# Image 0's statistics and five parameter rows first, later bulk loads, and 5x5 padding and shifted copies dealt to two engines and two queues

## The chip, the core and the metric

The kernel runs on one core of one Trainium2 chip. The core has five engines that run side by side, each with its own instruction stream: TensorE (PE in the rows; PEld is its weight load), VectorE (DVE), ScalarE (ACT), GpSimd (POOL) and SyncE (SP). DMA transfers are issued from SP and from ACT, each with a queue of its own (q1 and q10 in the profile). The metric is the device time of one launch in microseconds (us).

## What is computed

The reference takes four images of 128 channels by 32 x 32 points and sends them through four layers. Cut to what the change touches, and to the order of the rest:

```python
x = L0_conv(x)                       # group norm (8 groups), q k v, softmax attention over 1024 points, 4 heads, x + proj
x = x + L1_conv(_gn(x))              # 5x5 window attention, see below
t = _to_tokens(x)
t = t + L2_attn(_ln_t(t))            # linear attention
t = t + L2_ffn(_ln_t(t))             # 8 batch-normed mixtures: W1, W2, Wo
t = t + L3_attn(_ln_t(t))            # global and local attention, fusion, feed-forward
t = t + L3_ffn(_ln_t(t))             # graph attention over 524288 edges chooses 2 of 4 experts
return _from_tokens(t, x)

def L1_conv(x):                      # patches: the 25 shifts of x, padded by 2 on each side
    p = extract_patches(x).reshape(N, 8, 16, 25, H, W)
    q = x.reshape(N, 8, 16, 1, H, W)
    att = softmax((p * q).sum(axis=2, keepdims=True), axis=3)
    return einsum('ndhw,od->nohw', (p * att).sum(axis=3).reshape(N, D, H, W), w_out) + b_out
```

## The kernel before

The kernel is one program of stages. Each stage is a block of instruction streams, one for each engine, and ends when all of its engines have ended. The order inside each stream is written out by hand, and engines wait for each other on semaphores.

**The opening** (`begin`) loads parameters and images, makes constants, and computes the first layer's q, k and v for image 0. ACT issues two weight loads (`PRESSING`), then 24 loads of parameter rows into `table`, then ten more weight loads into `raw`. SP issues image 0, then everything in the list `straight`: among it the three mixture weights `m1`, `m2`, `mo` (512 KB each), six `wide` and five `gat` rows that are broadcast to all 128 partitions, and the three other images. PE turns the first weights, then `table` (whose columns become `k.cols`), both with transposes that DVE carries off (L439). Then DVE runs `Opening.normalise`: statistics of image 0 (L907 to L909), an average over groups by PE (L923), a root by ACT (L928), and the normalised image (L919). PE multiplies it into q, k and v (L937, L940), ACT carries these off, and DVE splits q and k into three BF16 parts (L967, L970). SP stores the parts (`opened.store`, L975, 768 KB each for q and k), and SP and ACT read them back as `stacks`, six loads of 256 KB each (`start_stacks`, L600). Meanwhile PE turns the other 21 weight tiles once all `loaded` signals are in, DVE carries them off, prepares parameters (L455 to L475), and runs `make_bounds`.

**Images 0 to 3** then go through the same two steps, the first three in a loop. `dense_attention` starts when the stacks are in (L691). It also loads a share of the edge list (`es_raw`) from SP. `local_attention` then computes the 5x5 layer. By symmetry only 13 of the 25 shifts are multiplied (`mirrored`): the scores of the other 12 are shifted copies of the first. DVE makes 26 products (L1118), PE sums them into `ps`, DVE copies `ps` in two halves into the `padded` buffer (L1124), ACT copies them from there into `in_rows` (L1173), SP issues 12 shifted copies of `padded` into `moved` (L1103), and ACT copies `moved` into `in_rows_b` in two halves (L1184). PE turns `in_rows` (L1064) and `in_rows_b` (L1076) to tokens, and the softmax follows on DVE (L1146 onward) and ACT. For images 0 to 2 the `Opening` of the next image runs between these: its statistics on DVE after the padding, its root (L928) on ACT after `in_rows`, two of its products (L937) on PE and their carrying off by ACT (L163) ahead of `in_rows_b`. The next image's stacks are loaded during the rest of the stage.

Layers two to four follow. They are touched only where the mixture weights are used.

Of the kernel before, what the change touches and what calls it, by code (L numbers as in the profile page):

```python
# [9 lines left out]
ALU = mybir.AluOpType  # L10
# [3 lines left out]
P = 128  # L14
B, IMG = 4, 32
# [266 lines left out]
def begin(nc, k, w, parts, pad):  # L282

    with ExitStack() as c:
# [23 lines left out]
        for name in ("L0_conv_qkv_w", "L0_conv_proj_w", "L1_conv_w_out", "L3_attn_g_in_w", "L3_attn_g_out_w",  # L308
# [22 lines left out]
        images = [(k.x_cm[:, b], w["x"][b].rearrange("c h w -> c (h w)")) for b in range(B)]  # L331
        straight += images[1:]
        PRESSING = 2
        n_loads = len(straight) + len(sources) - PRESSING
# [3 lines left out]
        order = [0, None] + list(range(1, len(groups)))  # L338
# [11 lines left out]
        def _(pool):  # L350
# [6 lines left out]
            nc.gpsimd.memset(k.stacks[STACK:STACK + 3, 1, 0:3], 1.0).then_inc(v_cleared, 1)  # L357
            pool.wait_ge(v_cleared, 3)
# [3 lines left out]
            make_constants(nc, k, link, False)  # L362

        @block.sync
        def _(sp):
            sp.dma_start(*images[0]).then_inc(image_in, 16)
            for out, in_ in straight:
                sp.dma_start(out, in_).then_inc(loaded, 16)
            opened.store(sp)
            start_stacks(sp, k, 32, 0)  # L370
            sp.wait_ge(loaded, 16 * n_loads)

        @block.tensor
        def _(pe):
            def turn(i):
# [3 lines left out]
                for t, tile in enumerate([table[:]] if j is None else groups[j][0]):  # L379
                    last = nc.tensor.transpose(bank_of(i)[:, t * P:(t + 1) * P], tile, k.ident[:])  # L380
# [5 lines left out]
            pe.wait_ge(rows_in, 16 * len(rows))  # L386
# [8 lines left out]
        def carry_turned(i):  # L395
            j = order[i]
            out = k.cols[:].unsqueeze(1) if j is None else groups[j][1]
# [3 lines left out]
        def _(act):  # L401
            def load(i):
                first, source = sum(n_tiles[:i]), sources[i]
                return act.dma_start(raw[:, first:first + n_tiles[i], :].rearrange(
                    "p (r q) n -> p r q n", q=source.shape[1] // P), source.rearrange("(r p) (q n) -> p r q n", p=P, n=P))

            for i in range(PRESSING):
                load(i).then_inc(pressing_in, 16)
            act.wait_ge(cleared, 1)
            for r, a in rows:  # L410
                v = as_rows(a)
                act.dma_start(table[r:r + v.shape[0], :], v).then_inc(rows_in, 16)
            for i in range(PRESSING, len(sources)):
                load(i).then_inc(loaded, 16)
            act.wait_ge(made, FIRST_CONSTANTS)
            opened.root(act)
            act.wait_ge(off, 2)
            for j in range(2):
                v = C_MOE + E1 * (4 + 5 * j)
                nc.scalar.activation(k.bn[:, j, 0, :], k.cols[:, v:v + E1], ACT.Sqrt,  # L420
                                     bias=k.eps[:, 1:2]).then_inc(scaled, 1)
# [8 lines left out]
            opened.carry_off(act, 5)  # L430
            start_stacks(act, k, 32, 1)

        @block.vector
        def _(dve):
# [6 lines left out]
            nc.vector.memset(k.stacks[STACK:STACK + 3, 1, 3:8], 1.0)  # L441
# [4 lines left out]
            dve.wait_ge(image_in, 16)  # L446
            opened.normalise(dve, link)
            opened.subtract(dve, nc.vector)
# [4 lines left out]

            w_kv = k.w_kv[:].rearrange("p (g d) -> p g d", d=32)
# [12 lines left out]
            dve.wait_ge(scaled, 2)  # L467
# [8 lines left out]
            make_bounds(nc, k, dve, link, whole, listed)  # L476

# [112 lines left out]

def start_stacks(queue, k, hd, j):
# [18 lines left out]
def dense_attention(nc, k, hd, o_cm, bias, w_out, finish, beside=None):  # L610
# [3119 lines left out]
```

## Time and profile before

| what | us |
|---|---|
| median of 3 runs | 2399.32 (2396.82 to 2401.18) |
| the profiled execution | 2399.74 |
| its span, from the first to the last instruction | 2398.0 |
| opening, until the first score of image 0 | 58.2 |
| images 0 to 3, both layers | about 857 |
| layers two to four | about 1483 |

The span is what the rows below divide up; 1.7 us of the execution lie around it. Times in rows are counted from the start of the span. The name on the left of an arrow is what is written, on the right what is read.

### The profile page before, as it was taken

Reading aid. Unit: us, or ns where it says so; the run is one execution under the profiler, and the core shown is the slowest. Engines: PE = TensorE matmul, PEld = TensorE weight load, DVE = VectorE, ACT = ScalarE, POOL = GpSimd, SP = SyncE. Lnnn points to the kernel's source line nnn. Section 1 sums busy time; section 2 is a strip of 40 time slices with the busy share of each in tenths; the row PEclk is TensorE's granted clock in tenths of the full one; section 3 lists DMA queues with packets and bytes.
Section 4 is the critical chain, followed back from the end, with each engine's and each line's share of the span. In section 5 each row is a group of like instructions: output and inputs, shape, how many; then the busy total and the mean of one; then the engine's idle time right before and its main releaser. Section 6 shows DMA issues by size and latency. Waiting matters only on the chain. (4 is left out here: it accounts for less than half of the span.)

```text
span 2398.0 us, 27115 instructions
## 1 busy us (share of the span) xinstructions
PE 1912.5 (80%) x9142; PEld 901.9 (38%) x9142; DVE 1577.9 (66%) x3665; ACT 1042.2 (43%) x1734; POOL 699.6 (29%) x679
## 2 busy tenths in 40 slices
PE   2976987788589757679985888888887987997994
PEld 1322422332243223446653222322332232785663
DVE  4787777768676866645755576565566654573887
ACT  1433151234304214635541667656665655113664
POOL 3302700630161032014442213313224124024760
PEclk8987998889699878779996999998998997666997
DMA  7002200300030000021002101101101100003310
GB/s 200 1 21 56 48 2 25 80 18 21 13 91 1 21 8 1 1 85 36 5 17 79 42 18 40 43 16 34 52 17 27 29 3 7 11 2 109 12 9 36
DMA packets 54678, 79.88 MB, mean 33 GB/s; under 512 B 16865, under 2 KB 27736, under 8 KB 54305
## 3 DMA queue, kind: packets, MB, share of 16 engines
q1 hardware_dynamic: 44806, 69.14, 9.9%
q10 hardware_dynamic: 6426, 7.99, 1.6%
q0 software_dynamic: 3328, 1.28, 1.1%
q8 instruction: 62, 1.02, 0.2%
q14 instruction: 56, 0.45, 0.1%
HBM read 49.84 MB, written 24.68 MB: 31 GB/s over the span
## 5 line engine op out<-in xcount | busy, mean ns | idle before, releaser
L2475 DVE TENSOR_REDUCE f_half_max<-f_ring 128x1 f32<-128x512 f32 x512 | 334.0, 684 | 275.2 <-PE f_ring L2138 274.3
L2358 ACT ACTIVATE f_probs<-f_ST 128x512 f32<-128x512 f32 x512 | 293.0, 597 | 211.9 <-PE f_ST L2165 207.6
L2138 PE MATMUL f_ring<-f_stacks 96*128 96x512 bf16 x512 | 206.7, 404 | 52.9 <-DVE f_half_max L2475 25.8
L809 DVE TENSOR_REDUCE att_half_max<-att_ring 128x1 f32<-128x512 f32 x256 | 162.4, 684 | 85.9 <-PE att_ring L691 84.8
L2165 PE MATMUL f_ST<-f_stacks 99*128 99x512 bf16 x512 | 203.8, 403 | 11.8 <-ACT f_probs L2358 11.8
L792 ACT ACTIVATE att_probs<-att_ST 128x1024 f32<-128x1024 f32 x128 | 129.4, 1024 | 154.2 <-PE att_ST L716 154.0
L2182 PE MATMUL f_O<-f_probs,f_v_ext 128*32 128x512 f32 x1024 | 154.2, 678 | 0.1
L2138 PEld LDWEIGHTS f_ring<-f_stacks 96*128 96x128 bf16 x512 | 50.6, 99 | 246.7 <-DVE f_half_max L2475 151.6
L716 PE MATMUL att_ST<-stacks 96*128 96x512 bf16 (+1 forms) x512 | 137.3, 397 | 0.0
L734 PE MATMUL att_O<-att_probs,v_ext 128*64 128x512 f32 x512 | 132.0, 641 | 6.4 <-DVE att_den L828 5.0
L1279 DVE TENSOR_TENSOR loc_weighed<-loc_wide,l_pad 128x512 f32<-128x512 f32 x200 | 124.4, 683 | 14.6 <-PE loc_wide L1233 9.5
L1725 ACT ACTIVATE bm_h<-bm_ps,bn 128x512 f32<-128x512 f32 x128 | 99.6, 778 | 78.1 <-PE bm_ps L1692 72.9
L691 PE MATMUL att_ring<-stacks 96*128 96x512 bf16 x256 | 95.0, 424 | 42.7 <-DMA stacks<-parts_dram 23.7
L1748 POOL TENSOR_TENSOR bm_h<-bm_h,bm_mix 128x512 f32<-128x512 f32 x64 | 81.8, 1299 | 159.8 <-ACT bm_h L1725 88.2
L3212 POOL DMA_INDIRECT ti_row<-features,slot_from x104 | 107.9, 1038 | 49.5 <-issue 49.2
L1090 POOL MEMSET loc_padded<- 104x1296 f32 x4 | 4.7, 1180 | 377.6 <-POOLq L43 377.6
L1261 POOL TENSOR_TENSOR loc_partial<-loc_partial,loc_weighed 128x512 f32<-128x512 f32 x88 | 110.1, 1273 | 10.4 <-DVE loc_weighed L1279 7.0
L1239 PE MATMUL loc_acc<-loc_weighed,turned 128*128 128x512 f32 x208 | 107.4, 600 | 0.4
L2046 PE MATMUL f_ring<-f_hot 128*64 128x64 bf16 x1024 | 90.6, 366 | 7.9 <-DVE f_hot L2493 7.9
L2046 PEld LDWEIGHTS f_ring<-f_hot 128*64 128x64 bf16 x1024 | 87.1, 274 | 24.3 <-issue 14.5
L2493 DVE TENSOR_SCALAR f_hot<-f_xn 128x256 bf16<-128x256 bf16 x512 | 72.4, 220 | 35.0 <-issue 19.1
L1056 PE MATMUL loc_ps<-loc_prod,place 128*32 128x512 f32 (+1 forms) x208 | 57.9, 724 | 30.1 <-DVE loc_prod L1118 30.1
(595 smaller groups left out, 3693.4 us busy)
## 6 DMA issues: line engine op xcount, KB each, us to landing
f_stacks<-f_parts SPq DMA_DIRECT2D x192, 64.0 KB, 2.2
parts_dram<-l_parts SPq DMA_DIRECT2D x8, 768.0 KB, 3.6
stacks<-parts_dram SPq DMA_DIRECT2D x24, 256.0 KB, 9.7
stacks<-parts_dram ACTq DMA_DIRECT2D x24, 256.0 KB, 10.7
f_parts<-f_parts SPq DMA_DIRECT2D x8, 768.0 KB, 3.6
es_raw<-L_ffn_edge_index SPq DMA_DIRECT2D x8, 512.0 KB, 4.7
bm_mix<-mix SPq DMA_DIRECT2D x8, 512.0 KB, 9.4
xn_cm<-x SPq DMA_DIRECT2D x4, 512.0 KB, 3.6
```

Of the source, the lines that this page charges most:

```text
L716: last = nc.tensor.matmul(ST[:, s % 2, n * BANK:(n + 1) * BANK], k.stacks[0:rows, 1, per * h + j, m * P:(m + 1) * P], k.stacks[0:rows, 0, ...
L734: last = nc.tensor.matmul(O[at:at + width, :], k.v_ext[:, m, h, :], probs[:, s % probs_ring, n * BANK:(n + 1) * BANK], start=(m == 0), sto ...
L792: nc.scalar.activation(probs[:, s % probs_ring, :], ST[:, s % 2, :], ACT.Exp).then_inc(probs_ready, 1)
L809: nc.vector.tensor_reduce(half_max[:, h % 2, t, n:n + 1], ring[:, i % RING], AX.X, ALU.max, negate=True).then_inc(reduced, 1)
L1261: nc.gpsimd.tensor_tensor(partial[:, n], partial[:, n], weighed[:, i % RING], ALU.add).then_inc(added, 1)
L1279: nc.vector.tensor_tensor(o_, a, v, ALU.mult).then_inc(weighed_ready, 1)
L2046: last = nc.tensor.matmul(bank[64 * a:64 * a + 64, 0:64], low, high, start=(start and m == ms[0]), stop=(stop and m == ms[-1]), tile_posit ...
L2138: nc.tensor.matmul(ring[:, i % RING], f.stacks[0:STACK, 0, at, t * P:(t + 1) * P], f.stacks[0:STACK, 1, at, n * BANK:(n + 1) * BANK], star ...
L2165: nc.tensor.matmul(ST[:, i % HALVES], f.stacks[0:STACK + 3, 1, h % HEADS, m * P:(m + 1) * P], f.stacks[0:STACK + 3, 0, h % HEADS, n * BANK ...
L2182: last = nc.tensor.matmul(O[at:at + 32, :], f.v_ext[:, h // HEADS % 2, m, h % HEADS, :], f.probs[:, s % PROBS, n * BANK:(n + 1) * BANK], s ...
L2358: nc.scalar.activation(f.probs[:, s % PROBS, n * BANK:(n + 1) * BANK], ST[:, i % HALVES], ACT.Exp).then_inc(probs_ready, 1)
L2475: nc.vector.tensor_reduce(f.half_max[:, h % 2, t, n:n + 1], ring[:, i % RING], AX.X, ALU.max, negate=True).then_inc(reduced, 1)
```

## The change

- **Queues of the opening.** ACT issues the two pressing weight loads and the first five parameter rows (`near`), and no others. SP issues image 0, then the other 19 rows (`far`), the ten other weight loads, and what is left in `straight`. `m1`, `m2`, `mo` move to the linear attention stage, and images 1 to 3 each to the dense attention of the image before.
- **Order of the opening.** The statistics of image 0 (`collect`, split off `normalise`) come first on DVE. `table` is turned twice: its first seven columns after the first weights, the others with the later weights. `make_bounds` moves to between the normalised image and the split. ACT runs a square root of a constant ahead of its wait for the statistics, and the batch norm's roots go behind the last carrying off. The clearing of `stacks` moves from DVE and POOL to the end of POOL's list, as one piece.
- **The 5x5 step.** DVE pads the first half, ACT the second, both from `ps`. ACT copies `in_rows` from `ps`. SP issues seven of the shifted copies and ACT five (`MOVED_BY_ACT`), ahead of the root of the next image. ACT carries the first half of `moved` into `in_rows_b`, DVE the second, after `normalise`.

```diff
-                    (k.m1[:], w["L2_ffn_W1"].rearrange("e d h -> d e h")),
-                    (k.m2[:], w["L2_ffn_W2"].rearrange("e d h -> d e h")),
-                    (k.mo[:], w["L2_ffn_Wo"].rearrange("e d h -> d e h")),
...
-        straight += images[1:]
+        PRESSING, NEAR = 2, 5
+        near, far = rows[:NEAR], rows[NEAR:]
...
+        order = [0, "near", "far"] + list(range(1, len(groups)))
...
-            nc.gpsimd.memset(k.stacks[STACK:STACK + 3, 1, 0:3], 1.0).then_inc(v_cleared, 1)
...
             make_constants(nc, k, link, False)
+            nc.gpsimd.memset(k.stacks[STACK:STACK + 3, 1], 1.0).then_inc(v_cleared, 1)
...
+            sp.dma_start(k.x_cm[:, 0, :], image(w, 0)).then_inc(image_in, 16)
+            sp.wait_ge(cleared, 1)
+            for r, a in far:
+                load_row(sp, r, a).then_inc(loaded, 16)
+            for i in range(PRESSING, len(sources)):
+                load(sp, i).then_inc(loaded, 16)
             for out, in_ in straight:
                 sp.dma_start(out, in_).then_inc(loaded, 16)
             opened.store(sp)
...
-            pe.wait_ge(rows_in, 16 * len(rows))
+            pe.wait_ge(rows_in, 16 * NEAR)
             turn(1)
...
             act.wait_ge(made, FIRST_CONSTANTS)
+            nc.scalar.activation(centre[:, 0:1], k.eps[:, 0:1], ACT.Sqrt).then_inc(scaled, 1)
             opened.root(act)
...
             opened.carry_off(act, 5)
+            act.wait_ge(off, 3)
+            for j in range(2):
...
             start_stacks(act, k, 32, 1)
...
-            nc.vector.memset(k.stacks[STACK:STACK + 3, 1, 3:8], 1.0)
+            dve.wait_ge(image_in, 16)
+            opened.collect(link)
             carry_off(0)
             carry_off(1)
...
             opened.normalise(dve, link)
+            make_bounds(nc, k, dve, link, whole, listed)
             opened.subtract(dve, nc.vector)
...
                 beside.load(sp, edges_loaded)
+                if next_image is not None:
+                    sp.dma_start(*next_image).then_inc(image_in, 16)
...
+MOVED_BY_ACT = 5
...
-                    for j in range(1, n_a):
...
+                    move(sp, range(1, n_a - MOVED_BY_ACT))
...
-                    for n in range(NC2):
-                        nc.vector.tensor_copy(padded[:, 2 + n * lines:2 + (n + 1) * lines, 2:2 + IMG],
-                                              ps[0:rows_a, n].rearrange("p (a b) -> p a b", b=IMG)).then_inc(pad_ready, 1)
+                    nc.vector.tensor_copy(pad_of(0), by_lines(ps[0:rows_a, 0])).then_inc(pad_ready, 1)
                 link = linker(dve, chained)
                 if opened is not None:
+                    opened.collect(link)
                     opened.normalise(dve, link)
+                if mirrored:
+                    dve.wait_ge(moved_ready, 16 * (n_a - 1))
+                    carry_b(nc.vector.tensor_copy, 1).then_inc(lower_ready, 1)
...
+                    nc.scalar.copy(pad_of(1), by_lines(ps[0:rows_a, 1])).then_inc(pad_ready, 1)
...
+                for n in (1, 0):
+                    if mirrored and n == 0:
+                        act.wait_ge(pad_ready, NC2)
+                    nc.scalar.copy(in_rows[:, n * BANK:(n + 1) * BANK], ps[0:rows_a, n]).then_inc(rows_ready, 1)
+                if mirrored:
+                    move(act, range(n_a - MOVED_BY_ACT, n_a))
                 if opened is not None:
                     opened.root(act)
...
                     act.wait_ge(moved_ready, 16 * (n_a - 1))
...
+                    carry_b(nc.scalar.copy, 0).then_inc(upper_ready, 1)
...
+            for out, name in ((k.m1[:], "W1"), (k.m2[:], "W2"), (k.mo[:], "Wo")):
+                sp.dma_start(out, w[f"L2_ffn_{name}"].rearrange("e d h -> d e h")).then_inc(k.mixtures_in, 16)
...
+            pe.wait_ge(k.mixtures_in, 48)
```

At three places the order of an engine's instructions is shown, numbered as they stand on that engine. The first is SP at the end of its list in the opening, before: `gat` are the broadcast rows, `xn_cm<-x` the images, `parts_dram` the stored parts.

```order
18 L368 DMA gat<-L_ffn_b_gat 128x16
19 L368 DMA gat<-L_ffn_ln_gamma 128x16
20 L368 DMA gat<-L_ffn_ln_beta 128x16
21 L368 DMA gat<-L_ffn_att_src 128x16
22 L368 DMA gat<-L_ffn_att_dst 128x16
23 L368 DMA xn_cm<-x 128x1024 x3
24 L975 DMA parts_dram<-l_parts 128x3x1024 x2
25 L600 DMA stacks<-parts_dram 32x4x1024 x6
```

The same place on SP after the change:

```order
44 L378 DMA gat<-L_ffn_b_gat 128x16
45 L378 DMA gat<-L_ffn_ln_gamma 128x16
46 L378 DMA gat<-L_ffn_ln_beta 128x16
47 L378 DMA gat<-L_ffn_att_src 128x16
48 L378 DMA gat<-L_ffn_att_dst 128x16
49 L996 DMA parts_dram<-l_parts 128x3x1024 x2
50 L613 DMA stacks<-parts_dram 32x4x1024 x6
```

The three images between the broadcast rows and the parts are gone, and the stretch stands behind 44 other DMAs of SP, where it stood behind 17.

The second place is DVE at the start of the opening, before: the first weights and the parameter rows are carried off (`turned`, `cols`), and then the statistics of image 0 begin.

```order
1 L441 MEMSET stacks 3x5120
2 L439 COPY turned<-ps_w 128x512
3 L439 COPY cols<-ps_w 128x128
4 L445 TENSOR_SCALAR qb<-cols 128x1
5 L907 BN_STATS op_stats<-xn_cm 128x6 x2
6 L908 BN_AGGR op_s<-op_stats 128x2
7 L909 SCALAR_TENSOR_TENSOR op_s<-op_s 128x1
8 L911 COPY op_s<-op_ps 128x2
```

The same place on DVE after the change:

```order
1 L923 BN_STATS op_stats<-xn_cm 128x6 x2
2 L924 BN_AGGR op_s<-op_stats 128x2
3 L925 SCALAR_TENSOR_TENSOR op_s<-op_s 128x1
4 L448 COPY turned<-ps_w 128x512
5 L448 COPY cols<-ps_w 128x7
6 L455 TENSOR_SCALAR qb<-cols 128x1
7 L932 COPY op_s<-op_ps 128x2
```

The clearing is gone from DVE, the statistics stand ahead of what is carried off, and seven columns are carried off instead of 128.

The third place is ACT in the 5x5 step of images 0 to 2, after the change: `loc_padded` and `loc_rows` are the padded scores and `in_rows`, the root of the next image is the row that writes `op_s`, and `loc_rows_b` is `in_rows_b`.

```order
46 L1208 COPY loc_padded<-loc_ps 104x16x32
47 L1214 COPY loc_rows<-loc_ps 104x512 x2
48 L1065 DMA loc_moved<-loc_padded 8x1148 x5
49 L949 ACTIVATE op_s<-op_s,eps 128x1
50 L163 ACTIVATE loc_prod<-op_ps,qb 128x512 x2
51 L1069 COPY loc_rows_b<-loc_moved 96x512
52 L1226 ACT_TABLE_LOAD
```

One padding copy and five DMA issues have come in ahead of the root, and one of the two copies into `loc_rows_b` is gone from ACT.

## Rows read from the trace of the kernel before

**Rows 1.** Stretch 0 to 58: us, busy PE, PEld, DVE, ACT, POOL; PEclk, DMA share, GB/s.

```profile
0.00:58.00 58.00, 12.43 (x52) 7.57 (x52) 26.16 (x64) 10.76 (x15) 19.86 (x46) 0.82 0.81 205
```

**Rows 2.** Timeline of the opening (start, us, engine, line, operation; in brackets idle before).

```profile
6.03 1.08 PE L380 MATMUL ps_w<-ident,raw 128*128 128x128 f32 x4 [6.03 <-DMA raw<-L_conv_proj_w]
...
14.56 0.47 PE L380 MATMUL ps_w<-ident,table 128*128 128x128 f32 x1 [7.45 <-DMA table<-L_attn_gn_b]
...
17.29 0.86 DVE L909 SCALAR_TENSOR_TENSOR op_s<-op_s 128x1 f32<-128x1 f32 x1
...
20.13 1.28 ACT L928 ACT_TABLE_LOAD   x1 [20.13 <-DVE op_s L913]
...
23.40 5.75 PE L937 MATMUL op_ps<-b_h,turned 128*128 128x512 f32 x8 [4.61 <-DVE b_h L919]
...
29.01 1.22 DVE L967 TENSOR_TENSOR b_qk<-b_qk,l_parts 128x1024 f32<-128x1024 f32 x1 [5.67 <-ACT l_parts L960]
...
31.98 2.51 PE L380 MATMUL ps_w<-ident,raw 128*128 128x128 f32 x21 [0.25 <-DMA xn_cm<-x]
32.69 2.36 DVE L970 TENSOR_TENSOR l_parts<-b_qk,l_parts 128x1024 bf16<-128x1024 f32 x2 [0.21 <-ACT l_parts L960]
...
43.78 0.06 DVE L3165 MEMSET left<- 128x3 f32 x1
...
47.04 0.48 DVE L3178 MEMSET gat_num<- 128x512 f32 x1 [0.17 <-DVE gat_den L3178]
...
58.19 0.59 PE L691 MATMUL att_ring<-stacks 96*128 96x512 bf16 x1 [23.69 <-DMA stacks<-parts_dram]
```

**Rows 3.** Timeline of the opening: DMA issues of SP (SPq) and ACT (ACTq).

```profile
1.27 0.42 SPq L368 DMA_DIRECT2D w_kv<-L_attn_w_qkv  x1
1.86 0.53 ACTq L412 DMA_DIRECT2D table<-L_conv_gn_gamma  x1
...
9.79 0.39 ACTq L404 DMA_DIRECT2D raw<-L_conv_w_out  x1
9.91 0.36 SPq L368 DMA_DIRECT2D wide<-L_attn_gn_g  x1
...
13.26 3.89 ACTq L404 DMA_DIRECT2D raw<-L_attn_ffn_w  x2
14.11 3.21 SPq L368 DMA_DIRECT2D gat<-L_ffn_ln_beta  x1
...
19.90 2.10 SPq L368 DMA_DIRECT2D xn_cm<-x  x3
39.59 3.07 SPq L600 DMA_DIRECT2D stacks<-parts_dram  x6
```

**Rows 4.** Stretch 15 to 18, columns as in Rows 1.

```profile
15.00:18.00 3.00, 0.03 (x1) 0.00 (x0) 2.76 (x6) 0.00 (x0) 2.71 (x3) 1.00 1.03 134
```

**Rows 5.** Timeline of the 5x5 step of image 1.

```profile
410.53 1.29 DVE L1124 COPY loc_padded<-loc_ps 104x512 f32<-104x512 f32 x2 [2.07 <-PE loc_ps L1056]
411.32 1.17 ACT L1173 COPY loc_rows<-loc_padded 104x512 f32<-104x512 f32 x2 [21.98 <-DVE loc_padded L1124]
...
411.85 8.18 SPq L1103 DMA_DIRECT2D loc_moved<-loc_padded  x12
...
415.01 0.29 ACT L928 ACTIVATE op_s<-op_s,eps 128x1 f32<-128x1 f32 x1 [2.53 <-DVE op_s L913]
...
421.87 1.14 ACT L1184 COPY loc_rows_b<-loc_moved 96x512 f32<-96x512 f32 x2 [0.37 <-DMA loc_moved<-loc_padded]
```

**Rows 6.** Line L1184, all images: what ACT sat idle for before it (us, times).

```profile
  DMA loc_moved<-loc_padded: 10.9, 4
```

**Rows 7.** Timeline of the 5x5 step of image 3.

```profile
845.25 8.01 SPq L1103 DMA_DIRECT2D loc_moved<-loc_padded  x12
...
855.01 1.14 ACT L1184 COPY loc_rows_b<-loc_moved 96x512 f32<-96x512 f32 x2 [9.13 <-DMA loc_moved<-loc_padded]
```

**Rows 8.** ACT's issues of the stacks: duration ns (min/median/max), first and last start.

```profile
L600 ACTq DMA_DIRECT2D stacks<-parts_dram x24: 359/455/1126, 39.6 to 666.9; - x24
```

More of the change, by code:

```diff
@@ L378, in turn @@
                     pe.wait_ge(off, i - 5)
[L379 to L380 removed]
+                if j == "near":
+                    last = nc.tensor.transpose(bank_of(i)[:, 0:C_MOE], table[0:C_MOE, :], k.ident[0:C_MOE, 0:C_MOE])
+                else:
+                    for t, tile in enumerate([table[:]] if j == "far" else groups[j][0]):
+                        last = nc.tensor.transpose(bank_of(i)[:, t * P:(t + 1) * P], tile, k.ident[:])
                 last.then_inc(turned, 1)
@@ L401, in _ @@
         def _(act):
[L402 to L405, printed above, removed]
             for i in range(PRESSING):
-                load(i).then_inc(pressing_in, 16)
+                load(act, i).then_inc(pressing_in, 16)
             act.wait_ge(cleared, 1)
[L410 to L414, printed above, removed]
+            for r, a in near:
+                load_row(act, r, a).then_inc(rows_in, 16)
             act.wait_ge(made, FIRST_CONSTANTS)
+            nc.scalar.activation(centre[:, 0:1], k.eps[:, 0:1], ACT.Sqrt).then_inc(scaled, 1)
             opened.root(act)
             act.wait_ge(off, 2)
[L418 to L421, printed above, removed]
             for j in range(2):
@@ L1024, in local_attention, with pad_of, by_lines, move @@
                 opened.signals(*opening_signals)
+            rows_b_ready = (upper_ready, lower_ready)
+            lines = IMG // NC2
+            def pad_of(n):
+                return padded[:, 2 + n * lines:2 + (n + 1) * lines, 2:2 + IMG]
+            def by_lines(x):
+                return x.rearrange("p (a b) -> p a b", b=IMG)
+            def move(queue, shifts):
+                flat = padded[:].rearrange("p a b -> p (a b)")
+                flat_moved = moved[:].rearrange("p a b -> p (a b)")
+                size = IMG * R - 4
+                queue.wait_ge(pad_ready, NC2)
+                for j in shifts:
+                    dy, dx = divmod(order[j], 5)
+                    start = (4 - dy) * R + 4 - dx
+                    queue.dma_start(flat_moved[(j - 1) * H:j * H, 0:size],
+                                    flat[j * H:(j + 1) * H, start:start + size]).then_inc(moved_ready, 16)
+            def carry_b(copy, n):
+                return copy(by_lines(in_rows_b[:, n * BANK:(n + 1) * BANK]), moved[:, n * lines:(n + 1) * lines, 0:IMG])
             def att_bank(g):
@@ L1182, in _ @@
                     act.wait_ge(moved_ready, 16 * (n_a - 1))
-                    for n in range(NC2):
-                        nc.scalar.copy(in_rows_b[:, n * BANK:(n + 1) * BANK].rearrange("p (a b) -> p a b", b=IMG),
-                                       moved[:, n * lines:(n + 1) * lines, 0:IMG]).then_inc(rows_b_ready, 1)
+                    carry_b(nc.scalar.copy, 0).then_inc(upper_ready, 1)
                 for u in range(2):
```

89 lines of the change are left out of this document (45 added, 44 removed).

## Prediction

> **What bounds the kernel now.** I read the busy time by stretch first, then the timeline of the opening in order of time, then the timeline of the 5x5 step for each image, and last the lines whose waits end on a DMA. Two stretches matter; the 1483 us of layers two to four are touched only by where the mixture weights are loaded.
>
> In the opening no compute engine is the bound: of 58 us PE is busy for 12.4 and DVE for 26.2, the DMA engines for 0.81 of it [rows 1]. It is a chain of waits. PE has the first weights at 6.03, then waits until 14.56 for the last of the 24 parameter rows. Only behind their columns does DVE take the statistics of image 0 (done at 18.15), ACT then loads a table for its root (1.28 us), and the products start at 23.40. The split of q and k ends at 32.69 + 2.36 = 35.05 [rows 2]. The parts are stored, SP starts on the stacks at 39.59 [rows 3], and the first score waits for these until 58.19 [rows 2]: 18.6 us behind that first issue. The DVE work that ends at 47.52 is not on this chain [rows 2].
>
> In the 5x5 step the end is set by `in_rows_b`. SP's 12 shifted copies take 8.18 us to issue for image 1, 0.68 each, and 1.84 us behind the last issue ACT can go on. But ACT was itself only just done with the next image's products: it waited 0.37 us there [rows 5]. In all four images the wait is 10.9 us [rows 6], of which image 3, which has no next image, has 9.13 [rows 7]. So images 0 to 2 hold 1.8 us together.
>
> **The change, part by part.**
>
> *Opening, up to the split.* With five rows instead of 24, and 0.33 us an issue (24 from 1.86 to 9.79 [rows 3]), the rows are issued by 3.5, and I take them as landed when the weights are (6.03). That moves PE's second turn from 14.56 to about 7.1, behind the first turn of 1.08 us: 7.5 us. Statistics lie beside these turns instead of behind them; from the columns to 18.15 they were 2.6 us, and the table load is done while ACT has nothing else: 1.3 us. Together 11.4 us; the split would end at about 23.7. `make_bounds` takes 3.7 us (43.78 to 47.52) and now lies in DVE's wait of 5.67 ahead of L967 [rows 2]; without that cover it would cost at most those 3.7 us. POOL, which clears `stacks` last, is busy for 19.9 of the 58 us [rows 1]. Both are costed at nothing.
>
> *Opening, the store.* The parts are stored by SP, and SP's list grows. Behind image 0 come 19 rows (6.3 us at 0.33), ten weight loads (5.0 at 0.50, from the seven issued between 9.79 and 13.26) and seven loads at about 0.43 (3.0), from about 1.3: the first broadcast row is issued at about 15.5, where it was at 9.91 [rows 3]. These eleven broadcasts are slow. Between 15 and 18, with nearly nothing else of SP's in flight, the DMA engines are fully busy (1.03) and move 134 GB/s [rows 4], where the whole opening has 205 at a share of 0.81 [rows 1]. SP itself stands for 3.21 us at one of them [rows 3]. From the first broadcast's issue until the three images behind them had landed it took 31.98 - 9.91 = 22.1 us [rows 2, 3]. After the change the parts take the place of the images, with the same 1.5 MB. By that the store ends at 15.5 + 22.1 = 37.6. Some of the 22.1 was not the broadcasts' own: the mixture weights stood ahead of them, and ACT's ten loads shared the engines. I take off 2 us for it, an estimate, and have the store end at 35.5. If nothing stood in its way, it would end 4.5 us behind the split, as now (35.05 to 39.59): at 28.2. These are the ends, 28.2 and 37.6; I choose near the upper, since it is the row of this queue in this stretch. The stacks then start 39.6 - 35.5 = 4.1 us earlier and take their 18.6 us as before, with the edge list inside them as now. The gain is 4.1 us (2.0 to 11.4). The other 7.3 us go into the new wait behind the broadcasts.
>
> *Images 0 to 2.* The padding in two halves at once saves about 0.6 us at its start. From then ACT makes three copies of 0.59 (half of L1173's 1.17): for image 1 it is done at 412.3. Five issues at 0.68 take 3.4, so the root comes at 415.7 instead of 415.01, or at 415.1 if issuing begins while the last copy still runs [rows 5]. So it is 0.7 or 0.1 us late, and what stands behind it is late too: DVE's normalised image, PE's two products, ACT's carrying off, and then ACT's half of `in_rows_b`, which PE turns first. What was given back is the wait for the copies, 1.8 us over three images [rows 5 to 7]. Three times 0.7 less 1.8 is a loss of 0.3; three times 0.1 less 1.8 a gain of 1.5. I take a gain of 0.5. If the issues cost nothing, the gain would be 1.8 plus three times 0.6, 3.6 us. DVE's half of `in_rows_b` lies in a wait and hides; it saves nothing, as the softmax starts on the first half.
>
> *Image 3.* No root follows. SP begins 0.6 us earlier, has seven issues of 0.67 instead of 12, and would be done at 849.3 instead of 853.26; ACT's five end before that. Behind the last issue the 1.75 us to 855.01 stay [rows 7]. The gain is 3.9 us.
>
> The Trainium skill speaks against this term (DMA: Bandwidth & Descriptors, section Issuing engines are not separate DMA queues): several issuing engines only save issue time, "which is usually small relative to the DMA itself". Here the row shows 8.0 us of issue against 1.75 us from the last issue to its landing. By the row the term is 3.9 us, by the Trainium skill's "usually" next to nothing.
>
> *The rest* is costed at nothing. Images 1 to 3 are loaded beside the dense attention of the image before, the mixture weights beside the linear attention, a whole stage before their use. Without that cover each load of 512 KB would cost some 2.6 us by the opening's 205 GB/s [rows 1].
>
> **The sum.** 4.1 + 0.5 + 3.9 = 8.5 us off the profiled execution's 2399.74, which lies 0.4 above the median of the runs: 2391.2.
>
> **The rivals.**
>
> *The store is not held up.* If the broadcasts run clear of the other loads, the whole 11.4 us reach the first score: with the other 4.4 us, 15.8 off, 2384. For it speaks that 3 MB less are moved before the stacks; against it the 134 GB/s at full engines. Chance 0.18.
>
> *SP's one queue eats the gain.* ACT stood for 3.89 us at two loads that elsewhere take 1.0 [rows 3]. If SP, with all the loads, stands as long once and the 2 us taken off above do not exist, the store ends at 37.6 + 2.9 = 40.5, 0.9 later than now. With the other 4.4 us: 2396. Chance 0.15.
>
> *The copies are bound by their transfer.* Then dealing out the issues saves nothing in images 0 to 3, and the opening alone remains: 2399.7 - 4.1 = 2395.6. The 0.67 us steps of the issues and the short landing speak against it. The sentence of the Trainium skill above would have it so. Chance 0.05.
>
> *Slower: ACT's issues hold the root.* Place: between `in_rows` and L928, images 0 to 2. With i us for an issue the root is 5i - 2.7 late, three times, less the 1.8; and in image 3 the gain shrinks to 7.6 - 5i. With the opening's 4.1 the sum is 20i - 21.6: no gain from 1.08 us, slower by 0.2% from 1.32. ACT's slowest issue of the stacks took 1.13 us, the median 0.46 [rows 8]. At 1.5 us image 3 gains nothing and images 0 to 2 lose 12.6: 8.5 us slower, 2408. Chance 0.06.
>
> **How the numbers follow.** The forecast has 0.56, with an own range of 2387 to 2394 (store between 32 and 37.6, images 0 to 2 between -0.3 and 1.5). The rivals have 0.18, 0.15, 0.05 and 0.06. The range 2382 to 2397 takes in all but the last and some tails. About 0.2% of the time, 4.8 us, is what runs of this kernel can tell from no change. Forecast and first rival are beyond it, but for a little: faster 0.72. The second and third rivals lie within it: same 0.22. Slower 0.06.
>
> **What the new profile would show.** The products of the opening starting near 12 instead of 23.40; the split ending near 24; then SP's `parts_dram` issues behind a long wait or a long issue of `gat` rows, and the stacks starting at 35 to 36, the first score near 54. If the stacks start near 28, the first rival holds; if at 39 or later, the second. In images 0 to 2 the root right behind five issues on ACT, the first reduction of the softmax within 0.6 us of its old distance from the padding; in image 3 ACT's copy of the first half about 4 us earlier. The forecast is wrong if the broadcasts drain faster than in the 22.1 us, if the stacks take other than 18.6 us, or if ACT's issues are far from 0.68 us.

## The result and the profile after

The changed kernel takes 2381.39 us (median of 6 runs, 2374.24 to 2384.88) against 2399.61 for the kernel before in the same comparison. The ratio is 0.9925, 95% interval [0.9907, 0.9944]. The forecast was 2391.2 with a range from 2382.0: the gain is 18.2 us instead of 8.5, and the time lies 0.6 us below the range. The changed kernel profiled a second time, in another comparison, gives the scatter; its column stands beside. All are us, worked out from the starts of the rows named (the end of a stage is the last row of its residual on DVE).

| stretch of the profiled execution | before | after | after, again |
|---|---|---|---|
| opening, to the first score (L691, now L704) | 58.19 | 47.83 | 46.45 |
| four times first score to padding (dense attention, products) | 560.26 | 560.81 | 559.22 |
| images 0 to 2, padding to end of layer, sum | 209.71 | 208.90 | 209.16 |
| image 3, padding to end of layer | 66.65 | 63.60 | 63.15 |
| end of image 3, counted from the start | 910.58 | 896.56 | 893.40 |
| layers two to four, counted from there | 1487.4 | 1481.4 | 1484.3 |
| span | 2398.0 | 2378.0 | 2377.7 |

What is left up to 910.58 are the three steps to the next image, 15.8 before and 15.4 after.

The timeline of the opening of the changed kernel; it answers to [rows 2, 3]:

```profile
6.93 0.27 PE L390 MATMUL ps_w<-ident,table 7*128 7x7 f32 x1 [0.54 <-DMA table<-L_conv_b_out]
...
8.45 0.29 ACT L949 ACTIVATE op_s<-op_s,eps 128x1 f32<-128x1 f32 x1 [3.21 <-DVE op_s L934]
...
10.48 5.68 PE L958 MATMUL op_ps<-b_h,turned 128*128 128x512 f32 x8 [2.77 <-DVE b_h L940]
...
15.08 0.35 SPq L378 DMA_DIRECT2D wide<-L_attn_gn_g  x1
...
19.74 0.43 SPq L378 DMA_DIRECT2D gat<-L_ffn_att_dst  x1
20.02 2.98 DVE L991 TENSOR_TENSOR l_parts<-b_qk,l_parts 128x1024 bf16<-128x1024 f32 x2
...
21.90 1.50 SPq L996 DMA_DIRECT2D parts_dram<-l_parts  x2
...
25.82 0.47 PE L393 MATMUL ps_w<-ident,table 128*128 128x128 f32 x1 [7.07 <-DMA gat<-L_ffn_att_dst]
...
29.61 2.95 SPq L613 DMA_DIRECT2D stacks<-parts_dram  x6
...
47.83 0.59 PE L704 MATMUL att_ring<-stacks 96*128 96x512 bf16 x1 [17.05 <-DMA stacks<-parts_dram]
```

The small columns are turned at 6.93, the split ends at 20.02 + 2.98 = 23.00, and SP reaches its first broadcast row at 15.08, all within 0.7 us of the forecast. The eleven broadcast issues run without a stall, 0.43 each. Everything loaded is in at 25.82, where PE goes on; the stacks start at 29.61, not at 35 to 36. In the second profile these two are at 23.97 and 27.76:

```profile
23.97 0.48 PE L393 MATMUL ps_w<-ident,table 128*128 128x128 f32 x1 [5.45 <-DMA gat<-L_ffn_att_dst]
...
27.76 3.30 SPq L613 DMA_DIRECT2D stacks<-parts_dram  x6
...
46.45 0.58 PE L704 MATMUL att_ring<-stacks 96*128 96x512 bf16 x1 [18.33 <-DMA stacks<-parts_dram]
```

Two stretches of the changed kernel in which its broadcasts are under way (columns as in [rows 4]):

```profile
15.00:18.00 3.00, 2.42 (x14) 1.60 (x14) 1.23 (x1) 2.97 (x4) 2.80 (x3) 1.00 0.36 91
18.00:21.00 3.00, 0.76 (x7) 0.56 (x6) 2.73 (x2) 2.55 (x4) 2.65 (x4) 0.97 0.27 58
```

The DMA engines are 0.36 and 0.27 busy here, and ACT's queue (q10) moves nothing. In the stretch of [rows 4], from 15 to 18, the two queues of the kernel before have (packets, MB, share of the 16 engines):

```profile
q1 hardware_dynamic: 286, 0.13, 71.6%
q10 hardware_dynamic: 492, 0.27, 31.3%
```

SP's queue (q1) filled most of the engines there, and it was carrying broadcasts: by the packets in the trace, all of `wr` and `w_gat`, which stand between the mixture weights and the broadcasts in SP's list, had begun by 12.1. A packet of the six `wide` broadcasts took 101 ns in the mean in that execution, and 36 and 34 ns in the two profiles of the changed kernel. So the broadcasts were slow in the kernel before, but they are not slow by themselves. Beside them ran ACT's weight loads.

The 5x5 step of image 1 after the change, against [rows 5]:

```profile
400.87 0.59 ACT L1208 COPY loc_padded<-loc_ps 104x512 f32<-104x512 f32 x1 [21.18 <-PE loc_ps L1101]
400.88 0.69 DVE L1159 COPY loc_padded<-loc_ps 104x512 f32<-104x512 f32 x1 [2.07 <-PE loc_ps L1101]
401.35 0.58 ACT L1214 COPY loc_rows<-loc_ps 104x512 f32<-104x512 f32 x1
...
401.61 0.66 ACTq L1065 DMA_DIRECT2D loc_moved<-loc_padded  x1
401.82 0.60 ACT L1214 COPY loc_rows<-loc_ps 104x512 f32<-104x512 f32 x1
402.31 2.66 ACTq L1065 DMA_DIRECT2D loc_moved<-loc_padded  x4
...
405.02 0.29 ACT L949 ACTIVATE op_s<-op_s,eps 128x1 f32<-128x1 f32 x1 [2.60 <-DVE op_s L934]
...
408.56 0.42 DVE L1069 COPY loc_rows_b<-loc_moved 96x512 f32<-96x512 f32 x1 [1.61 <-DMA loc_moved<-loc_padded]
...
410.47 0.69 ACT L163 ACTIVATE loc_prod<-op_ps,qb 128x512 f32<-128x512 f32 x1 [0.67 <-PE op_ps L958]
411.05 0.60 ACT L1069 COPY loc_rows_b<-loc_moved 96x512 f32<-96x512 f32 x1
...
412.30 0.99 DVE L1184 TENSOR_REDUCE loc_small<-loc_turned 128x32 f32<-128x800 f32 x1 [3.32 <-PE loc_turned L1121]
```

The root stands right behind the five issues (402.31 + 2.66 = 404.97), as forecast, but the first of these starts at 401.61, while ACT's copies still run. So the root is 4.14 us behind the padding where it was 4.48. ACT's half of `in_rows_b` waits for no copy any more; DVE's half waited 1.61 us for the copies and is still done 2.07 us before ACT's begins.

Image 3 after the change, against [rows 7]:

```profile
833.68 4.88 SPq L1065 DMA_DIRECT2D loc_moved<-loc_padded  x7
...
834.41 3.03 ACTq L1065 DMA_DIRECT2D loc_moved<-loc_padded  x4
...
840.50 0.62 ACT L1069 COPY loc_rows_b<-loc_moved 96x512 f32<-96x512 f32 x1 [6.00 <-DMA loc_moved<-loc_padded]
```

SP is done with its issues after 4.88 us instead of 8.01, and 1.94 us later ACT goes on.

### The profile page after: what moved, and what is told of

It is laid out like the page before. It is cut to its first block and busy times, and to the rows that moved or that the text cites. A ratio compares the mean times of both kernels' runs of the same rounds, so it can differ in the third digit from the quotient of the medians.

```text
span 2378.0 us, 27128 instructions
## 1 busy us (share of the span) xinstructions
PE 1904.3 (80%) x9143; PEld 901.3 (38%) x9143; DVE 1575.2 (66%) x3665; ACT 1041.1 (44%) x1735; POOL 705.8 (30%) x679
## 5 line engine op out<-in xcount | busy, mean ns | idle before, releaser
L2209 PE MATMUL f_ST<-f_stacks 99*128 99x512 bf16 x512 | 203.3, 402 | 11.7 <-ACT f_probs L2402 11.7
L1317 DVE TENSOR_TENSOR loc_weighed<-loc_wide,l_pad 128x512 f32<-128x512 f32 x200 | 124.6, 683 | 17.6 <-PE loc_wide L1271 12.9
L704 PE MATMUL att_ring<-stacks 96*128 96x512 bf16 x256 | 93.8, 419 | 36.8 <-DMA stacks<-parts_dram 17.1
L1299 POOL TENSOR_TENSOR loc_partial<-loc_partial,loc_weighed 128x512 f32<-128x512 f32 x88 | 110.0, 1271 | 12.9 <-DVE loc_weighed L1317 9.4
```

The lines of the kernel that those rows point to most:

```text
L1299: nc.gpsimd.tensor_tensor(partial[:, n], partial[:, n], weighed[:, i % RING], ALU.add).then_inc(added, 1)
L1317: nc.vector.tensor_tensor(o_, a, v, ALU.mult).then_inc(weighed_ready, 1)
L2209: nc.tensor.matmul(ST[:, i % HALVES], f.stacks[0:STACK + 3, 1, h % HEADS, m * P:(m + 1) * P], f.stacks[0:STACK + 3, 0, h % HEADS, n * BANK ...
```

## The experiments

The theory: now that the split ends early, the loads that the change takes out of the opening would hold the store, and the broadcasts do not; in the 5x5 step it is the issue of the copies that is shared; and what exceeds the two is the scatter of the clock. The rivals: the broadcasts hold the store; the copies are bound by their transfer; the rest is a real gain in later layers. In the kernel before nothing held the store: its stacks start 39.59 - 35.05 = 4.54 us behind the split, the 4.5 us that the prediction took for a store with nothing in its way. The edits are against the changed kernel where nothing else is said. The first four ran together (before 2397.95, 17 runs).

**The changed kernel once more**, without an edit.

> The changed kernel once more, unaltered. Its profiled execution was 18 to 20 us faster than the one before, of which the marks account for 14.0 by the end of image 3 (10.4 by the first score of image 0, 3.5 in the softmax of image 3); the other 6 us of that execution lie in layers two to four, which took 1481.4 us instead of 1487.4. Theory A: those 6 us are scatter of one execution, so another profile of the same kernel has layers two to four anywhere from 1478 to 1490, and the first score again at 47.8. Rival B: the change itself made them faster (the mixture weights or the images come from elsewhere); then they take 1480 to 1483 again.

2383.12 (6 runs), ratio 0.9934 [0.9912, 0.9955]. The marks are in the table above: layers two to four take 1484.3, so of the 6.0 us by which they were shorter half is gone. Over the fourteen profiles of this study they take 1481.4 to 1494.4, and the 560 us between first score and padding 547.2 to 567.8. These stretches hold no gain that can be told from scatter.

**The opening alone**: the 5x5 step is that of before.

```diff
-MOVED_BY_ACT = 5
...
-                    move(sp, range(1, n_a - MOVED_BY_ACT))
+                    for j in range(1, n_a):
...
-                    nc.vector.tensor_copy(pad_of(0), by_lines(ps[0:rows_a, 0])).then_inc(pad_ready, 1)
+                    for n in range(NC2):
```

> Only the opening and the moved loads; the 5x5 step is as before. Theory A: first score near 47.8, the marks of images 0 to 3 then 10 us ahead of before to the end of image 3, the whole 9 to 12 us faster than before (ratio 0.995 to 0.9965). Rival B (layers two to four are faster because of the moved loads): another 4 to 6 us, ratio 0.993 to 0.994.

2386.24 (6 runs), ratio 0.995 [0.9932, 0.9968]: 11.7 us faster by the medians. Its stacks start at 27.66 and its first score is at 46.12, 12.07 earlier than before: the opening alone gives what the first score shows.

**The 5x5 step alone**, put into the kernel before:

```diff
+MOVED_BY_ACT = 5
...
+                    move(sp, range(1, n_a - MOVED_BY_ACT))
...
+                    nc.vector.tensor_copy(pad_of(0), by_lines(ps[0:rows_a, 0])).then_inc(pad_ready, 1)
...
+                    carry_b(nc.vector.tensor_copy, 1).then_inc(lower_ready, 1)
```

> Only the 5x5 step is changed; the opening and all loads are as before. Theory A: first score at 58.2, the first reduction of the softmax 1.1 to 1.5 us earlier behind the padding in images 0 to 2 and 3.5 us in image 3, part of it lost again in the next stage by PE's clock; the whole 4 to 7 us faster, ratio 0.997 to 0.9985. My forecast had 0.5 over images 0 to 2 and 3.9 in image 3: 4.4. Rival B: the same, with layers two to four at 1487 as before.

2392.08 (12 runs), ratio 0.9972 [0.996, 0.9985]: 5.9 us faster by the medians, 3.6 to 9.6 by the interval. From padding to the end of the layer images 0 to 2 take 208.82 (before 209.71) and image 3 63.52 (66.65), 4.0 us together. By the medians the two parts add up to 17.6; the gain of the whole is 14.8 here and 18.2 above.

**All twelve copies issued by SP**, all else as changed:

```diff
-MOVED_BY_ACT = 5
+MOVED_BY_ACT = 0
```

> The changed kernel with all twelve shifted copies issued by SP, none by ACT. Issue as the bound (my theory): in image 3 the first reduction of the softmax comes 3.3 us later than in the changed kernel (five issues of 0.67 more on SP); in images 0 to 2 ACT's root comes 0.5 us earlier and the copies 3.4 later, and the reduction moves by less than 1 us each. Total 3 to 6 us slower than the changed kernel. Transfer as the bound (rival, what the Trainium skill's page DMA: Bandwidth & Descriptors, section Issuing engines are not separate DMA queues, would make of it): image 3 moves by under 1 us.

2382.99 (4 runs), ratio 0.9932 [0.991, 0.9955]: the median does not resolve it. The step itself does. Its image 3:

```profile
829.18 0.69 DVE L1159 COPY loc_padded<-loc_ps 104x512 f32<-104x512 f32 x1 [2.07 <-PE loc_ps L1101]
...
829.90 8.01 SPq L1065 DMA_DIRECT2D loc_moved<-loc_padded  x12
...
839.71 0.62 ACT L1069 COPY loc_rows_b<-loc_moved 96x512 f32<-96x512 f32 x1 [8.99 <-DMA loc_moved<-loc_padded]
...
841.32 0.99 DVE L1184 TENSOR_REDUCE loc_small<-loc_turned 128x32 f32<-128x800 f32 x1 [1.25 <-PE loc_turned L1121]
```

From padding to the first reduction it is 12.14, with the issues dealt out 9.15 and 9.07: the issue was the bound, not the transfer. To the end of the layer image 3 takes 66.59, as before (66.65), and images 0 to 2 take 210.92: nothing of the step's gain is left there. The root of image 1 is 3.75 us behind the padding without an issue on ACT, and 4.14 with five. So five issues of 0.66 us cost the root 0.4 us; the rest of them lies in ACT's wait for the statistics.

**What would hold the store.** Four kernels with one run each (before 2392.6, one run), so only their openings are read. First, the mixture weights are loaded in the opening again, ahead of the broadcasts:

```diff
+                    (k.m1[:], w["L2_ffn_W1"].rearrange("e d h -> d e h")),
+                    (k.m2[:], w["L2_ffn_W2"].rearrange("e d h -> d e h")),
+                    (k.mo[:], w["L2_ffn_Wo"].rearrange("e d h -> d e h")),
...
-            pe.wait_ge(k.mixtures_in, 48)
```

> The changed kernel with the three mixture weights (1.5 MB) loaded by SP in the opening again, at their old place in the list ahead of the broadcast rows. In the changed kernel all loads are in at 23.9, the stacks begin at 27.7 and the first score comes at 46.1 (three of its four profiles). My forecast took 2 us off for these weights and ACT's loads together. Theory A (each load of the 22.1 us costs its own transfer in this queue): the weights take 3 issues of about 1.5 us and 1.5 MB at about 290 GB/s, so all loads are in 5 us later, near 29, and the stacks begin 3 to 5 us later, near 31 to 32. Rival (the broadcasts themselves were the 22.1 us of before): under 1 us.

```profile
20.57 0.35 SPq L381 DMA_DIRECT2D wide<-L_attn_gn_g  x1
...
30.10 0.47 PE L396 MATMUL ps_w<-ident,table 128*128 128x128 f32 x1 [11.07 <-DMA gat<-L_ffn_att_dst]
...
33.88 2.94 SPq L616 DMA_DIRECT2D stacks<-parts_dram  x6
```

Second, images 1 to 3 stand behind the broadcasts again:

```diff
+        straight += [(k.x_cm[:, i, :], image(w, i)) for i in range(1, B)]
...
-            finish_attention(nc, k, b, x, edge_index, (k.x_cm[:, b + 1, :], image(w, b + 1)))
+            finish_attention(nc, k, b, x, edge_index)
```

> The changed kernel with images 1 to 3 (1.5 MB) loaded by SP in the opening again, behind the broadcast rows and ahead of the store of the parts. Theory A: 1.5 MB at about 370 GB/s and three issues; all loads are in 4 us later, near 28, and the parts, which stand behind them in the same queue, are stored 4 us later: the stacks begin near 31 to 32. Rival (only the broadcasts are slow, and images move beside them): under 1 us.

```profile
29.36 0.47 PE L394 MATMUL ps_w<-ident,table 128*128 128x128 f32 x1 [10.69 <-DMA xn_cm<-x]
...
33.10 2.95 SPq L614 DMA_DIRECT2D stacks<-parts_dram  x6
```

Third, ACT issues the ten weight loads again, behind its five rows:

```diff
-            for i in range(PRESSING, len(sources)):
-                load(sp, i).then_inc(loaded, 16)
...
+            for i in range(PRESSING, len(sources)):
+                load(act, i).then_inc(loaded, 16)
```

> The changed kernel with the ten other weight loads issued by ACT again, behind the five rows. SP comes to its broadcasts 5 us earlier, and they run beside ACT's loads. Theory A: the broadcasts take longer beside them, but begin earlier; all loads are in near 21 to 24, and the stacks begin where they did, 27.7, since the split (23.2) sets them; ACT's root moves by under 1 us. Rival (ACT's loads in the same engines were what made 22.1 us of 11): all loads in at 27 or later and the stacks at 30 or later.

```profile
10.19 0.28 ACT L949 ACTIVATE op_s<-op_s,eps 128x1 f32<-128x1 f32 x1
...
28.98 2.95 SPq L613 DMA_DIRECT2D stacks<-parts_dram  x6
```

Fourth, these three edits together, so that of the opening's change the order is left, with the 19 rows on SP:

> All three together: mixture weights, images and ACT's weight loads as before the change; of the opening only the order (statistics, five rows, roots) is the change's. Theory A, costs add: all loads near 32 as before the change, the stacks near 35.5 to 37, the first score near 54 to 55, which is what my forecast had for the changed kernel. So nearly all of the gain beyond 4 us would come from the loads that were taken out of the opening. Rival (order alone does it): stacks near 28 to 30.

```profile
17.09 0.35 SPq L380 DMA_DIRECT2D wide<-L_attn_gn_g  x1
...
31.44 0.47 PE L395 MATMUL ps_w<-ident,table 128*128 128x128 f32 x1 [10.67 <-DMA xn_cm<-x]
...
35.19 2.88 SPq L617 DMA_DIRECT2D stacks<-parts_dram  x6
...
53.45 0.58 PE L708 MATMUL att_ring<-stacks 96*128 96x512 bf16 x1 [17.05 <-DMA stacks<-parts_dram]
```

The stacks start at 27.76, 27.66 and 27.69 in three profiles with the changed opening (the changed kernel's second, the opening alone, all twelve on SP). Against these 27.7 the mixture weights alone push the stacks by 6.2 us and the images alone by 5.4, more than expected. ACT's weights, which the theory had at nothing, cost 1.3, and by another way: its issues hold the root (10.19 instead of 8.45), and the split ends later. That costs do not simply add, as the theory had it, shows in the fourth kernel: all three back cost 7.5 us, not 12.9. ACT then takes the ten weights off SP's list, and the broadcasts start at 17.09 instead of 20.57. The order, which this kernel keeps, brings the first score from 58.19 to 53.45; the loads taken out bring the rest.

One rule fits thirteen of the fourteen profiles, the kernel before among them: the stacks start 3.7 to 3.8 us behind the landing of the last load (where PE goes on), or 4.5 to 4.6 us behind the end of the split, whichever is later. (With ACT issuing the weights it is 4.9 behind the split.)

The fourth kernel's 35.19 and 53.45 are near the forecast's 35.5 and 54, but that is luck: it takes 18.1 us from a first broadcast at 17.09, and the forecast had 20 from 15.5. Nor does any of these kernels bring back the 22.1 us of before. From the first broadcast to the last image it is 14.28 us with the images back and 14.35 with everything back; with the mixture weights back it is 13.3 to the stacks, against 12.6 without, and what they cost lies ahead: the first broadcast is issued 5.5 us later. What they do not restore is ACT's ten weight loads beside the broadcasts: in the kernel before ACT issues them from 9.79 to 19.35, in these they are issued before the first broadcast. Whether that made the broadcasts slow was not tried and stays open.

**Broadcasts first** on SP's list, ahead of the 19 rows and the weights:

```diff
+            for out, in_ in straight[7:] + straight[:7]:
+                sp.dma_start(out, in_).then_inc(loaded, 16)
...
-            for out, in_ in straight:
-                sp.dma_start(out, in_).then_inc(loaded, 16)
```

> The changed kernel, but SP issues the eleven broadcast rows first, right behind image 0, and then the other wide loads, the 19 far rows and the ten weight loads. Theory A (with the images and mixture weights gone, the store waits only for the split; the broadcasts alone do not drain slowly): all loads in at 20 to 23 instead of 23.7 to 25.8, the stacks start at 27.3 to 27.8 and the first score is at 45.5 to 46.5, no better than in the three later profiles of the changed kernel (45.9 to 46.4). Rival (the broadcasts are slow by themselves and still hold the store): with them at the front everything behind them is late, all loads in no earlier than 24, or the split itself ends later than 23.5.

```profile
22.94 0.33 PE L393 MATMUL ps_w<-ident,table 128*128 128x128 f32 x1 [4.47 <-DMA raw<-L_attn_w_qkv]
...
27.27 3.12 SPq L613 DMA_DIRECT2D stacks<-parts_dram  x6
...
45.23 0.59 PE L704 MATMUL att_ring<-stacks 96*128 96x512 bf16 x1 [18.00 <-DMA stacks<-parts_dram]
```

This and the next two ran together (before 2396.78, 11 runs). 2373.77 in its one run. The split ends at 22.72 here, and the stacks start 4.55 us behind it: nothing is in the store's way. The broadcasts are long in by then. In the three profiles above the stacks start 4.99, 4.54 and 4.91 us behind the split, so the broadcasts cost 0.4 us there at most; in the first profile of the changed kernel it is 6.61, and they cost 2.1. Why the last broadcast came 1.9 us later in that profile is not settled.

**DVE carries both halves** of `moved` into `in_rows_b`, ACT none:

```diff
+                    carry_b(nc.vector.tensor_copy, 0).then_inc(upper_ready, 1)
...
-                if mirrored:
-                    act.wait_ge(moved_ready, 16 * (n_a - 1))
-                    carry_b(nc.scalar.copy, 0).then_inc(upper_ready, 1)
```

> The changed kernel, but DVE carries both halves of the moved copies into in_rows_b (0.42 us each) and ACT none. Theory A (in images 0 to 2 the copies are landed long before ACT is done with the next image's products, so ACT's own place in the order is what the softmax waits for): the first reduction comes 1.0 to 1.3 us earlier behind the padding in images 0 to 2 (10.3 to 10.8 instead of 11.4 to 11.8), within 0.3 of the old value in image 3, and 2 to 4 us less in all. Rival (PE, which multiplies the next image's products between the two turns, is the bound): the distance stays within 0.3 us of 11.4 to 11.8 and the time within 1 us.

Its image 1:

```profile
403.12 0.76 DVE L1069 COPY loc_rows_b<-loc_moved 96x512 f32<-96x512 f32 x2 [1.61 <-DMA loc_moved<-loc_padded]
...
404.87 0.82 PE L1121 MATMUL loc_turned<-ident,loc_rows_b 96*128 96x96 f32 x8
...
405.40 0.99 DVE L1185 TENSOR_REDUCE loc_small<-loc_turned 128x32 f32<-128x800 f32 x1 [1.52 <-PE loc_turned L1121]
```

2377.11 (6 runs), ratio 0.9919 [0.9887, 0.995]. From padding to the first reduction it is 10.66, 9.96, 10.20 in images 0 to 2 (11.74, 11.42, 11.78 in the changed kernel) and 8.90 in image 3. To the end of the layer images 0 to 2 take 205.26 instead of 208.90. PE no longer waits for ACT's copy behind the next image's products, as the theory had it. The marks show this gain; the intervals of the two kernels overlap.

**Both, and four copies on ACT** instead of five; then the same kernel again:

```diff
-MOVED_BY_ACT = 5
+MOVED_BY_ACT = 4
```

> Both of the former, and ACT issues four shifted copies instead of five (SP eight). Theory A: images 0 to 2 as with DVE carrying both halves, image 3 about 0.5 later by one more issue of SP; opening no later than 46.5. 2 to 4 us less than the changed kernel, ratio to the kernel before 0.990 to 0.993. Rival (the clock's scatter and the lost microsecond in the weighted sum eat it): ratio 0.993 to 0.995, not told apart from the changed kernel.

> The former kernel (broadcasts first, both halves of in_rows_b on DVE, four copies on ACT) unaltered, on another set of runs. Theory A: against the changed kernel it has 1.6 us less in the opening and some 3.6 us less in the 5x5 step, so 2376 to 2380, ratio to the kernel before 0.990 to 0.992; the dense attentions of the earlier profile (445 us over four images, where the changed kernel had 459) were scatter and come out between 445 and 465 again. Rival (its gain in the dense attention is real, since it starts at other times): the four dense attentions stay at or under 448 us and the ratio is 0.9895 or less.

The median is 2372.36 in both comparisons (6 runs each), the ratios 0.9908 [0.9879, 0.9938] and 0.9892 [0.987, 0.9914]. The root is 3.68 us behind the padding, and from padding to the end of the layer images 0 to 2 take 205.16 and 201.29, image 3 63.78 and 63.84. (Before in the second: 2400.04, 11 runs.) This version beats the kernel before. Its median is 9.0 us under that of the changed kernel (10.8 under its second), but the intervals of their ratios still overlap. The dense attentions do not explain it: in the two profiles they differ. From first score to padding in image 0 the first and the second profile have:

```profile
46.23:180.50 134.27, 113.83 (x472) 42.31 (x472) 107.49 (x210) 44.28 (x53) 22.59 (x9) 0.94 0.04 16
```

```profile
46.03:183.33 137.30, 118.98 (x472) 43.49 (x472) 107.64 (x209) 44.29 (x53) 22.58 (x9) 0.90 0.04 16
```

The same 472 matmuls at a granted clock of 0.94 and 0.90, 3.0 us apart; over the four images 547.2 and 561.7. That is scatter, and the rival that saw a gain there falls. The time came out 4 us under the theory's 2376 to 2380; which part of that is more than scatter stays open.

## Why the prediction was wrong

**The opening up to the split: right at its end, by two misses that cancel.** Forecast 23.7, measured 23.00; the first broadcast at 15.5, measured 15.08. But the products, forecast at 12, start at 10.48, and from there to the end of the split it is 12.5 us instead of 11.65. Both misses lie mostly in DVE rows that run beside selects of POOL. Before, L909 took 0.86 and L912 0.83 there (0.22 and 0.20 after); after, the second L988 row takes 1.82 and the two of L991 2.98 (1.23 and 2.36 before). The prediction put POOL at nothing; that POOL is what slows these rows was not tried. `make_bounds` and POOL's clearing cost nothing that shows.

**The opening, the store: this step failed.** The prediction carried the 22.1 us of the kernel before, from the first broadcast's issue to the last image, over to the broadcasts and the parts behind them, and took off 2 us for the loads beside and ahead. Measured, from the first broadcast's issue to the first stack it is 29.61 - 15.08 = 14.5 us, and 12.7 in the second profile. So 7.6 and 9.4 us had to come off, not 2. The 22.1 us belonged to the old order: with the images back behind the broadcasts the same list takes 14.3. The reading behind it was wrong in part. The broadcasts were indeed slow in [rows 4], but "nearly nothing else of SP's in flight" left out ACT, whose queue moved 0.27 of the 0.40 MB there; with nothing on ACT's queue the engines are 0.36 and 0.27 busy with the same broadcasts. What slowed them before stays open, as said above. In place of the predicted wait the store ends 4.5 us behind the split, or 3.8 behind the last broadcast where that is later. The term was sized 4.1 us; it measures 10.4 in the first profile, 11.7 in the second and 12.1 with the opening alone.

**The first rival** (11.4 us reach the first score, 2384) is what happened, but for the 2.1 us of the first profile. Its ground, 3 MB less ahead of the stacks, is borne out: either half, put back, costs 5.4 us or more. The chance of 0.18 was too small, since the 134 GB/s that spoke against it belonged to the old order. The second rival fails: SP had no long issue at all.

**The stacks to the first score: right.** 18.6 forecast, 18.2 and 18.7 measured.

**Images 0 to 2: the sum near by luck, its parts not.** Forecast 0.5, measured 0.8 and 0.55 at the end of the layer. Eight profiles with this step have 207.5 to 209.2 and two with the old one 209.7 and 210.1, so the gain is 0.5 to 2.7. But the sign named for it, a first reduction within 0.6 us of its old distance, missed: it came 1.1, 1.5 and 1.2 earlier. Of image 1's 1.52 us the root gives 0.34, and 0.48 are the end of ACT's wait and of the gap before its copy (from the end of its last product: 0.37 before, now -0.11). The other 0.70 is PE: the four matmuls ahead of that take 3.43 instead of 3.78, and from the copy's start to the reduction it is 1.25 instead of 1.60. The granted clock differs there:

```profile
415.00:424.00 9.00, 5.25 (x13) 2.64 (x14) 1.98 (x6) 3.79 (x6) 0.00 (x0) 0.50 0.27 37
```

```profile
405.00:413.00 8.00, 4.71 (x14) 2.23 (x15) 2.58 (x7) 3.45 (x5) 0.00 (x0) 0.79 0.16 31
```

Before, above, PE has the lower level (1.2 GHz, 0.50) throughout; after, below, it is partly at the higher. Most of it is gone again after the weighted sum that follows, where image 1 takes longer. Before and after, from 19 us behind the first reduction to the end of the layer:

```profile
442.47:480.03 37.56, 35.80 (x115) 16.02 (x114) 31.77 (x52) 1.52 (x2) 30.52 (x25) 0.99 0.50 121
```

```profile
431.30:470.17 38.87, 37.24 (x117) 16.69 (x116) 31.86 (x52) 1.69 (x2) 30.65 (x25) 0.92 0.50 118
```

1.31 us are lost there, at a granted clock of 0.92 instead of 0.99. That the one causes the other was not tried, and the second profile of the last kernel speaks against it: it has the early reduction and 37.58 in this stretch.

**Image 3: right, a little large.** Forecast 3.9, measured 3.54 at the first reduction (9.15 instead of 12.69) and 3.05 at the end of the layer. Landing behind the last issue takes 1.94 instead of 1.75. The sentence of the Trainium skill that issue is usually small relative to the DMA (DMA: Bandwidth & Descriptors, section Issuing engines are not separate DMA queues) does not hold for these copies: with all twelve on one queue 3.0 us come back.

**ACT's issues: right in the price, wrong in the place.** 0.66 us each, as taken. But they begin 0.74 us behind the padding, during ACT's copies, and DVE, which pads one half less, has the statistics earlier. So the root is 0.34 early and not late; the rival that ends slower had no ground.

**The rest: right.** The mixture weights are issued from 900.6 to 902.8 and first used at 1043.7; no image is waited for.

The corrected sum, from the changed kernel's two profiles: 10.4 + 0.8 + 3.05 = 14.2, and 11.7 + 0.55 + 3.5 = 15.8. Both lie inside the intervals of the two ratios (13.4 to 22.3 us, 10.8 to 21.1). What the medians show above that is within the scatter of the stretches that the change does not touch.

## What to carry to other kernels

The time of a slow stretch of a queue can belong to the order in which it was measured. Before it is carried over to another order, look at what was in flight beside it, on the other queues too, and let the range reach down to the work alone. A DMA issue on a compute engine's queue costs little where that engine's next work waits for others anyway: here five issues of 0.66 us cost 0.4. A copy that others wait for belongs on an engine that is idle when its input lands: the half that stood behind ACT's other work cost the first reduction 1.1 to 1.6 us, though it takes 0.60.

## What the runs showed of the hardware

The same code takes different times from one execution to the next: 134.27 and 137.30 us at a granted clock of 0.94 and 0.90 for the same 472 matmuls, 1481.4 to 1494.4 us for layers two to four. With six runs the intervals here are 9 to 15 us wide, so a gain of a few us is better read from marks inside the trace. The same broadcast took 101 ns a packet in one order of the loads and 34 to 36 in another. An ACT issue at 401.61 ran beside an ACT copy that lasted from 401.35 to 401.93. Twelve copies of one queue took 8.0 us to issue, 0.67 each, and were all landed 1.8 us after the last.
